# Projecting 128 distinct heads at once in a two-layer fused kernel, with its gathers and table clearing moved

**Trace summary.** One profiled execution on the slowest core, in us unless ns is written; L12 is line 12 of the kernel. 1 busy time (PEld: TensorE's weight loads), 2 busy tenths in 40 slices (PEclk: granted clock), 3 DMA queues, 4 the chain that ended last, 5 costly groups with the idle time before them and its releaser, 6 DMA issues.

```text
span 645.9 us, 7057 instructions
## 1 busy us (share of the span) xinstructions
PE 577.3 (89%) x2500; PEld 369.5 (57%) x2500; DVE 398.4 (62%) x715; ACT 212.0 (33%) x365; POOL 189.0 (29%) x177
## 2 busy tenths in 40 slices
PE   0789899599989989999999999997958798999997
PEld 0334357355536744778778866853315454668886
DVE  7978994999686275235363375557797456564220
ACT  0332110475575347412444155500325411212120
POOL 1100000433133132503814045356341454611000
PEclk9999899797897779999999999998997697999999
DMA  8500200000000000000200000000000000000000
GB/s 327 198 0 1 73 1 1 1 17 16 2 17 17 1 2 2 0 2 1 85 1 0 2 2 0 0 1 0 1 1 0 1 2 0 2 0 1 33 0 33
DMA packets 7106, 13.57 MB, mean 21 GB/s; under 512 B 2032, under 2 KB 5152, under 8 KB 6432
## 3 DMA queue, kind: packets, MB, share of 16 engines
q1 hardware_dynamic: 4480, 7.83, 3.7%
q10 hardware_dynamic: 2592, 5.30, 2.2%
HBM read 11.03 MB, written 1.05 MB: 19 GB/s over the span
## 4 chain that ended last, share of the span: by engine, by line
PE 75%; DVE 13%; ACT 5%; issue 4%; POOL 1%; DMA 0%; DVEq 0%; SPq 0%; ACTq 0%; POOLq 0%
PE bank L1553 23%; PE bank L1642 18%; PE bank L1759 7%; PE bank L1509 5%; PE bank L1567 4%; PE bank L1700 3%; PE bank L1588 2%; PE bank L1718 2%; DVE XH L1152 2%; PE bank L1498 2%; DVE U L1112 2%; ACT U L929 1%; PE bank L1659 1%; PE bank L1600 1%; DVE U L1119 1%
## 5 line engine op out<-in xcount | busy, mean ns | idle before, releaser
L779 POOL TENSOR_TENSOR U<-HT,U 128x512 f32<-128x512 f32 x54 | 58.8, 1108 | 83.4 <-PE bank L1759 44.4
L793 POOL TENSOR_TENSOR RSTD<-VEPS,NHALF 128x4 f32<-128x4 f32 x12 | 14.0, 1164 | 183.9 <-DVE VEPS L1141 183.8
L1759 PE MATMUL bank<-U 128*128 128x512 f32 x96 | 51.6, 643 | 15.2 <-issue 8.7
L1642 PE MATMUL bank<-WDN,HT 128*128 128x256 f32 x256 | 56.6, 379 | 0.0
L1553 PE MATMUL bank<-XTH,WUGH 128*128 128x512 f32 x128 | 55.5, 434 | 0.0
L1304 DVE SCALAR_TENSOR_TENSOR HT<-bank,WSUG,SG 128x512 f32<-128x512 f32 x32 | 23.9, 750 | 48.4 <-PE bank L1553 39.7
L1372 DVE TENSOR_TENSOR bank<-bank,U 128x512 f32<-128x512 f32 x54 | 37.5, 698 | 25.4 <-PE bank L1759 20.0
L1642 PEld LDWEIGHTS bank<-WDN,HT 128*128 128x128 f32 x256 | 48.5, 190 | 7.9 <-issue 1.4
L1553 PE MATMUL bank<-XTL,WUGH 128*128 128x512 f32 x128 | 50.4, 394 | 0.0
L1553 PE MATMUL bank<-XTH,WUGL 128*128 128x512 f32 x128 | 50.3, 393 | 0.0
L1553 PE MATMUL bank<-XT,WGHOST 128*128 128x512 f32 (+1 forms) x96 | 44.3, 615 | 3.9 <-DVE WGHOST L1124 2.1
(11 more groups left out here) (210 smaller groups left out, 1146.4 us busy)
## 6 DMA issues: line engine op xcount, KB each, us to landing
U<-in_w_ug ACTq DMA_DIRECT2D x2, 1024.0 KB, 11.0
U<-in_w_in SPq DMA_DIRECT2D x1, 1344.0 KB, 5.8
U<-in_gu_idx SPq DMA_DIRECT2D x1, 1120.0 KB, 7.5
X<-in_x SPq DMA_DIRECT2D x2, 512.0 KB, 10.2
WDN<-in_w_dn ACTq DMA_DIRECT2D x2, 512.0 KB, 13.7
U<-in_w_qkv SPq DMA_DIRECT2D x1, 1024.0 KB, 4.8
U<-HT SPq DMA_DIRECT2D x16, 64.0 KB, 2.0
CST<-in_cst ACTq DMA_DIRECT2D x1, 892.0 KB, 11.4
```

Source lines behind the costliest of these rows:

```text
L779: nc.gpsimd.tensor_tensor(W[n % WBUFS].rearrange("p (h c) -> p h c", c=HP), xd, ft.unsqueeze(2).to_broadcast([P, NH, HP]), ALU.mult).then_ ...
L1642: ins = nc.tensor.matmul(dst[:, i * D:(i + 1) * D], lhs(2 * j + i), rhs, start=(m == 0 and i == 0), stop=(m == last and i == 1), skip_grou ...
L1759: done(nc.tensor.matmul(dst[:, :], GM4[:, t, lv, :], W[n % WBUFS] if lv else XDT[b][:, t, :], start=(t == 0 and lv == LEVELS - 1), stop=Tr ...
```

**Timings so far.**

- median of 3 runs: 646.32 us
- profiled execution, its own time: 647.75 us
- its span in the trace: 645.9 us
- mean granted TensorE clock: 0.944
- TensorE matmul busy: 577.3 us (89%)
- VectorE busy: 398.4 us (62%)
- ScalarE busy: 212.0 us (33%)
- GpSimd busy: 189.0 us (29%)
- chain that ended last, by engine: PE 75%, DVE 13%, ACT 5%, issue 4%, POOL 1%

**Reference program.**

```python
q = jnp.einsum('bsd,hd->bhs', x, Wq)
keys = jnp.einsum('bsd,hd->bhs', x, Wk)
v = jnp.einsum('bsd,ed->bse', x, Wv).reshape(B, S, H, dv).transpose(0, 2, 1, 3)
k_idx = jnp.argsort(keys, axis=-1)          # top 32 and bottom 32 keys of each head, with their values
...
attn_top = jax.nn.softmax(q[..., None] * top_keys[:, :, None, :], axis=-1)
attn_bot = jax.nn.softmax(q[..., None] * bot_keys[:, :, None, :], axis=-1)
out = q_pos * out_top + (1.0 - q_pos) * out_bot      # q_pos: 1 where q > 0
...
x = x + 0.5 * ffn_lookup(layernorm(x))      # weights looked up in a table of 16
x = x + attn(layernorm(x))
x = x + 0.5 * ffn_lookup(layernorm(x))
x = x + 0.5 * ffn_hadamard(layernorm(x))
x = x + chunked_scan(layernorm(x))
x = x + 0.5 * ffn_hadamard(layernorm(x))
```

**Modification.** Keys and each of the two value components are now projected for all 128 heads at once: five projections per batch (k, v0, v1, q0, q1) in place of eight. ScalarE copies each half of such a bank twice, plain and reversed, into the two sets' tiles. GpSimd's clearing step stands right after the lookups and no longer waits for the third normalization. The value projections of batch 0 stand ahead of the fourth `front`. Both gathers of set 2 stand in set 1's second quad; set 3's gathers, set 2's values, the split of the next block's weights and the tail and normalization of that block are moved too.

```diff
-    out += tail(0, m0=4) + [("resid", 0), ("stats", 2)] + tail(1, 1, 0, 4) + tail(1, m0=4) + [("xhat", 2), ("front", 2)]
-    out += [("resid", 1), ("stats", 3)] + proj(0, "k0") + [("xhat", 3), ("clear",)] + keys(0, 0, 1, 2, 3) + [("front", 3)]
-    out += proj(0, "v00", "v01") + [("turn", 0)] + proj(0, "k1", "q0") + [("perm", 0), ("cast", 0, 0), ("hots", 0)]
-    out += proj(0, "v10", "v11") + [("lay", 0), ("cast", 0, 1)] + proj(0, "q1") + [("qt", 0)] + proj(1, "k0")
-    out += keys(1, 0, 1) + [("qm", 0)] + keys(1, 2, 3)
+    out += tail(0, m0=4) + [("clear",), ("resid", 0), ("stats", 2)] + tail(1, 1, 0, 4) + tail(1, m0=4) + [("xhat", 2), ("front", 2)]
+    out += [("resid", 1), ("stats", 3)] + proj(0, "k") + [("xhat", 3)] + keys(0, 0, 1, 2, 3) + proj(0, "v0", "v1") + [("front", 3)]
+    out += [("turn", 0)] + proj(0, "q0", "q1") + [("qt", 0), ("perm", 0), ("cast", 0, 0), ("hots", 0), ("lay", 0), ("cast", 0, 1)]
+    out += proj(1, "k") + keys(1, 0, 1) + [("qm", 0)] + keys(1, 2, 3)
 
     steps = {
-        (0, 0): [("gather", 0, 0), ("gather", 0, 1), ("turn", 1), ("cast", 1, 0), ("hots", 1), ("lay", 1)] + proj(1, "v00", "v01")
-                + [("cast", 1, 1), ("values", 0)],
-        (0, 1): [("perm", 1)] + proj(1, "k1") + keys(2, 0, 1),
+        (0, 0): proj(1, "v0", "v1") + [("gather", 0, 0), ("gather", 0, 1), ("turn", 1), ("cast", 1, 0), ("hots", 1), ("lay", 1)]
+                + proj(1, "q0") + [("cast", 1, 1), ("values", 0)],
+        (0, 1): [("perm", 1)] + proj(1, "q1") + keys(2, 0, 1),
         (0, 2): [("gather", 1, 0)] + keys(2, 2, 3) + [("turn", 2), ("hots", 2)],
-        (0, 3): [("gather", 1, 1), ("cast", 2, 0), ("lay", 2)] + proj(1, "v10") + [("values", 1), ("cast", 2, 1)],
-        (1, 0): proj(1, "v11") + [("perm", 2)] + keys(3, 0, 1),
-        (1, 1): proj(1, "q0") + keys(3, 2, 3) + [("combine", 0), ("turn", 3), ("hots", 3)],
-        (1, 2): [("gather", 2, 0)],
-        (1, 3): [("gather", 2, 1), ("lay", 3), ("cast", 3, 0)] + proj(1, "q1") + [("qt", 1), ("values", 2), ("qm", 1), ("cast", 3, 1)],
-        (2, 0): [("gather", 3, 0), ("gather", 3, 1), ("values", 3), ("perm", 3)],
+        (0, 3): [("gather", 1, 1), ("cast", 2, 0), ("lay", 2), ("values", 1), ("cast", 2, 1)],
+        (1, 0): [("perm", 2)] + keys(3, 0, 1),
+        (1, 1): [("gather", 2, 0), ("gather", 2, 1)] + keys(3, 2, 3) + [("hots", 3), ("combine", 0), ("turn", 3), ("values", 2)],
+        (1, 2): [("cast", 3, 0), ("lay", 3), ("qt", 1), ("qm", 1)],
+        (1, 3): [("cast", 3, 1), ("gather", 3, 0)],
+        (2, 0): [("gather", 3, 1), ("values", 3), ("perm", 3)],
         (2, 1): [("combine", 1), ("gsplit", 0), ("gsplit", 1)],
         (2, 2): [("gsplit", 2), ("gsplit", 3)],
-        (2, 3): [("oT", 0)] + end(2) + [("stats", 4), ("xhat", 4)],
-        (3, 0): [("gsplit", 4), ("gsplit", 5)],
-        (3, 1): [("front", 4), ("combine", 2)],
+        (2, 3): [("oT", 0), ("gsplit", 4), ("gsplit", 5)],
+        (3, 0): end(2) + [("stats", 4), ("xhat", 4)],
+        (3, 1): [("combine", 2)],
+        (3, 2): [("front", 4)],
     }
...
-PROJ = ("k0", "v00", "v01", "k1", "v10", "v11", "q0", "q1")
+PROJ = ("k", "v0", "v1", "q0", "q1")
...
                 looked_up(pool)
                 copied(pool, "foldug", 7)
-                pool.wait_ge(xhat_ready, T * (NORMS.index(2) + 1))
                 nc.gpsimd.memset(OHB, 0.0).then_inc(oh_zero, 1)
...
-                if name[0] == "k":
-                    dst, scale = KEYS[b][s], -1.0
-                else:
-                    dst, scale = V[b][s][int(name[2])], 1.0
-                link(nc.scalar.activation(dst[lo, ::-1], src[lo, :], ACT.Copy))
-                nc.scalar.activation(dst[hi, :], src[hi, :], ACT.Copy, scale=scale).then_inc(emptied(name, b), 1)
+                lo, hi = slice(0, 64), slice(64, P)
+                for s, heads in enumerate((lo, hi)):
+                    dst, scale = (KEYS[b][s], -1.0) if name == "k" else (V[b][s][int(name[1])], 1.0)
+                    link(nc.scalar.activation(dst[lo, ::-1], src[heads, :], ACT.Copy))
+                    ins = nc.scalar.activation(dst[hi, :], src[heads, :], ACT.Copy, scale=scale)
+                    if s == 0 and name == "k":
+                        ins.then_inc(first_keys, 1)
+                        act.wait_ge(first_keys, b + 1)
+                    elif s == 0:
+                        link(ins)
+                ins.then_inc(emptied(name, b), 1)
```

**Effect.** Run time stayed within half a per cent, up by 0.34%.

The changed kernel took 650.08 us (median of 20 runs, 644.18 to 652.31), against 647.89 us for the kernel before, 20 runs too. The ratio is 1.0034, with a 95% interval of 1.0019 to 1.0049: slightly slower, where 633.5 us was forecast. The profiled execution of the changed kernel took 650.92 us.

What follows compares the result with a forecast made beforehand. TensorE was taken to set the pace between 115 and 225 us, VectorE close behind. Savings of 15 to 17 us less about 4 us of new waits take 12 to 13 us off 646.3: 633.5 us, range 627 to 640.

Steps and rivals of the forecast that it cites:

- six projections fewer: Attention's projections on TensorE: six of sixteen go, at about 1.74 to 1.97 us each, saving 10.4 to 11.8 us.
- the earlier clearing: GpSimd clears tables from 98.6 to about 105 us, so the fourth normalization falls by 4.1 us and VectorE's key search starts earlier.
- 15 to 17 us: TensorE time saved by fewer projections, earlier clearing and two value projections filling the normalization hole, before new waits.
- ScalarE keeps its copies: ScalarE's copies of projections in the attention: twelve half-height pairs as before.
- the allowance of 3 to 5 us for set 3's gathers: New TensorE waits, 3 to 5 us: GpSimd must run the first combine (5.7 us) before splitting set 3's turned values.
- what follows should shift as a whole: Everything after the attention is bound by TensorE and should move earlier as a whole.
- The named way to the other side: TensorE waits at gathers for tables and split values, its clock falls longer; about 650 us. Slower by over 0.5%: chance 0.02.

**Why the prediction was wrong.**

**The main cause.** The change took out the work that it was forecast to take out, and lost nearly all of it again to two waits that its order of steps made. At the first scores of the attention TensorE stood 10.4 us for a bank that ScalarE freed late, and at set 3's gathers 7.2 us (3.3 and 3.9) for work queued in a poor order on VectorE, GpSimd and ScalarE: the query mask behind copies, and the split of set 3's values behind GpSimd's combine of set 0 (which weighs and adds the two halves of its result) and ScalarE's exponentials. By the start of the next feed-forward block the changed kernel was 1.0 us ahead of the kernel before; mending the first order brought 7.1 us more there, mending the second another 6.6, 14.7 us in all. With those orders alone rearranged, and the same instructions, the kernel took 633.68 us (ratio to the kernel before 0.9786, interval 0.9759 to 0.9813). As it stood it took 650.08 us, against 647.89 before (ratio 1.0034).

**Right: six projections fewer and the earlier clearing.** The prediction put 10.4 to 11.8 us on the projections and 4.1 us on the clearing. TensorE's busy time in projections fell from 35.3 to 21.9 us, by 13.4; no run has the fewer projections alone. With the clearing alone moved in the kernel before, the time was 644.02 us (ratio 0.9953), 3 us less; its fourth normalization took 1.38 us instead of 5.46. With all of it and the orders mended, the next feed-forward block begins 14.7 us earlier than before, close to the 15 to 17 us that the prediction had as its sum ahead of any new waits.

**Wrong, the first step: "ScalarE keeps its copies".** The prediction counted ScalarE's copies and found the same number; it did not ask where in ScalarE's program they stand, and its sum had no wait at the first scores. Batch 1's key projection was written by 127.8 us. ScalarE's next step was to lay out one-hots that VectorE finished at 132.8, then a cast, and only then the copies, until 138.05. The first scores reuse that bank. In the kernel before the same order stood in the list, but its projections kept TensorE busy until 140.62 us; ScalarE was through with the layout and the cast by then, and TensorE waited 1.40 us, little more than the two copies themselves took (1.21 us). TensorE now came 12.8 us earlier, and the queue showed. With the clearing alone moved it had begun to show: the wait was 3.29 us. With the layout and the cast put behind the first exponentials, the wait was 2.64 us, about the time of the four copies that the merged projection needs, and the kernel took 641.76 us (ratio 0.9926): 8.3 us less than the changed kernel.

The Trainium skill says of this, in PSUM — Partial Sum Buffer, "Engine vs sequencer instructions", that the queues of ScalarE, VectorE and GpSimd are strict FIFO. The trace agrees: data ready at 127.8 us was copied from 135.6 on, behind a step that was itself waiting.

**Wrong, the second step: the allowance of 3 to 5 us for set 3's gathers.** The place was right, the first combine ahead of the split on GpSimd; the size was not. The wait was 7.2 us in two pieces that hang together: when batch 1's query mask, for which a weighted sum ahead of the gather had waited 3.3 us, was moved out of the way, the gather waited 6.8 us instead of 3.9, and nothing came off the time (650.4 us, ratio 1.0045). When the split was then put ahead of the combine, and its casts ahead of the exponentials, in a kernel with the first scores' order mended and the mask moved, that wait fell from 6.76 to 1.57 us and the time from 640.72 to 633.68 us. That this is near the forecast of 633.5 is in part luck: it is the time of another order, and of a sum that still had 4 us of waits in it. With gathers, values, splits and the next block's tail put back where the kernel before had them, 643.67 us were measured (ratio 0.9933). So moving them was, in this order, a loss of 2.9 us at the start of the next block; the rest of the 6.4 us lies behind it, in blocks that the change does not touch.

**Wrong, the third step: "what follows should shift as a whole".** The attention still ended 1.0 us earlier in the changed kernel's trace than before, yet the run was longer. Between 439 and 457 us, in a scan that the change does not touch, the trace goes from 0.5 us ahead to 3.6 behind; TensorE was granted 0.74 of its clock between 450 and 460 us, where the kernel before had 1.00 there. The scan begins at a slightly different moment and its clock falls at other steps. In these two traces it is what makes the changed kernel slower rather than about equal. From the start of the next block's work on VectorE to the end of the span, the same work in every kernel, the traces take 382.7 us before and 386.9 in the changed kernel; with the mask moved or the gathers put back it is 382.6, with ScalarE's order mended 383.3, with both that order and the mask 385.6, with all orders mended 383.2. Why the clock fell there is open: no kernel here isolates it. The traced execution with the mask moved, 2.0 us ahead of the kernel before at the start of the next block, was the fastest of seven, and their median was 650.4 us, so that kernel too seems to lose time behind the attention in most executions.

**The named way to the other side came true in part.** The prediction gave 650 us for the case that TensorE reaches gathers before tables and values are ready and its clock falls longer, and thought it unlikely. TensorE did stand, and did run at 1.2 GHz behind the hole: scores took 2.09 us instead of 1.14 after 10.4 us of nothing, and between 200 and 225 us the granted clock was 0.69 instead of 0.77. The larger of the holes was not at a gather, though, but at a bank.

**What to carry to other kernels.**

When work is taken off the engine that leads, walk the queues of the engines that feed it: for each buffer that the leading engine will now ask for sooner, find the instruction that frees it and everything that stands ahead of that instruction in its engine's program, above all steps that wait for a third engine. A count of the same work says nothing about its place. And before moving a consumer forward (here two quads), put its producers in the order in which it asks for them. The two orders together were worth about 16 us here (650.08 to 633.68).

**What the runs showed of the hardware.**

VectorE's value copies (eight of 32x32) took 1.51 and 1.52 us where GpSimd was idle (set 3's, in the kernel before and in the changed one), 2.58 us where the last 1.2 us of a GpSimd step ran beside them, and 4.55 us where they fell on both steps of a split. In the same way the fourth normalization had taken 5.46 us beside the clearing and 1.38 us without it. The copies' rows in the changed kernel's timeline, then GpSimd's split beside those of 4.55 us:

```profile
155.73 2.58 DVE L1285 COPY U<-U 32x32 f32<-32x32 f32 x8
177.26 4.55 DVE L1285 COPY U<-U 32x32 f32<-32x32 f32 x8
222.73 1.52 DVE L1285 COPY U<-U 32x32 f32<-32x32 f32 x8
...
176.34 2.14 POOL L728 TENSOR_TENSOR HT<-HT,U 128x1024 f32<-128x1024 f32 x1 [13.73 <-ACT U L1004]
179.65 2.12 POOL L730 TENSOR_TENSOR U<-HT,U 128x1024 bf16<-128x1024 f32 x1 [1.17 <-ACT U L1004]
```

The Trainium skill, in SBUF — State Buffer, "SBUF: two separate sides", says that VectorE and GpSimd share a pair of ports, and that between GpSimd and certain VectorE operations the one that starts first holds it for a whole instruction while the other is blocked. These rows agree with that: up to 3 us of the copies and 4 us of the normalization went to an engine that had nothing to do with the data. Not every VectorE operation pays: the instructions of the key search beside a split (158.90 to 161.04 us) took 0.68 to 0.69 us, as they did elsewhere.

This bears on the second loss. The copies ahead of the query mask took 4.66 us beside GpSimd's combine and split. By an estimate from these rows (4.66 less 1.52), some 3.1 us of the 3.3 that TensorE waited for the mask come from that; no run takes GpSimd's work away there alone.

Executions of one kernel spread: the changed kernel's 20 went from 644.18 us (mean granted clock 0.936) to 652.31 us (0.929), and the shorter ones had the higher clock in the main.
